# Attention on one core: where the second half of the maximum products stands in TensorE's step

## The chip, the cores and the metric

The kernel runs on one core of a Trainium2 chip. The metric is the device time of one execution in microseconds (us). A core has a TensorE (matmuls, into the eight banks of PSUM), a VectorE, a ScalarE and a GpSimd (POOL in the profile), each with its own queue that is worked off in order, and SyncE (SP), whose queue here issues most of the transfers. The engines wait for each other by semaphores.

## The reference

The model has two layers on 2048 tokens of width 128. The first multiplies the output of a gated recurrence with that of an attention block followed by a dense mixture of experts; the second has another recurrence and a routed mixture of experts. The change touches the attention of the first layer alone:

```python
q, k, v = jnp.split(qkv, 3, axis=-1)          # 16 heads of width 8, 2048 tokens
scores = jnp.einsum('bhqd,bhkd->bhqk', q, k) / jnp.sqrt(jnp.float32(dh))
attn = jax.nn.softmax(scores, axis=-1)
ctx = jnp.einsum('bhqk,bhkd->bhqd', attn, v)
```

## The kernel before, in words

The attention is worked in **blocks**: one head for 512 queries, 16 heads x 4 groups of queries = 64 blocks, group by group. A block has four **steps** (`TC`), so there are 256 (`STEPS`). Queries and keys lie as bfloat16 parts in the tile `big`; keys 0 to 1023 use rows 0 to 63 of TensorE's array and keys 1024 to 2047 rows 64 to 127.

For each step TensorE issues three kinds of work:

- **Maximum products** (`maxima_half`, line 1401). A softmax needs the maximum of each query's scores. For 128 queries, a half is two matmuls, one on each row group, into two PSUM banks; half 0 has banks of its own and half 1 too. VectorE reduces the 1024 columns of a half with one instruction (line 995, tile `mx`). A half may be written again only when VectorE has reduced the one before it in the same banks (`mx_used`). The maxima run nine steps (`LEAD`) ahead of the scores.
- **Scores** (line 1417): four matmuls of 128 keys x 512 queries, 0 and 2 on the one row group, 1 and 3 on the other. They take turns in three PSUM banks (`SLOTS`), so a score waits for the exponential of the score three before it (`exp_done`). ScalarE makes the exponentials (line 743) into one of three probability buffers, which the trace calls `ctx_sb`, `xnT` and `xn_rows` after the memory that they use.
- **Values** (`weigh_values`, line 1429): four float32 matmuls that add probabilities times values, for the step two before; they collect in one bank over a block. Once a block ScalarE copies that bank out (line 750, tile `o_sum`), between the two pairs of exponentials of a step.

After a block's last maxima VectorE joins and negates them (`neg_m`, line 1004), POOL splits them into three bfloat16 parts (lines 614 to 618), and VectorE, after the next step's maxima, turns them (line 1012). SP's queue then writes them to memory (line 473), waits for the landing and reads them back into rows of the queries (line 479), so that the score matmul subtracts the maximum. In the first twelve blocks the same queue then issues the loads of a later head's keys (line 467), and after these the store of a block's output (line 486). ScalarE's copy waits for the store of two blocks earlier.

TensorE's order in a step is written out by hand:

```python
if i + LEAD < STEPS:
    maxima_half(i + LEAD, 0)
scores_pair(i, 0)
if i >= 2:
    weigh_values(i - 2)
if i + LEAD < STEPS:
    maxima_half(i + LEAD, 1)
scores_pair(i, 1)
```

The last nine steps have no maximum products.

Of the kernel before, what the change touches and what calls it, by code (L numbers as in the profile page):

```python
# [12 lines left out]
P = 128  # L13
N = 2048
T = N // P
CH = 512
C = N // CH
TC = CH // P
# [7 lines left out]
KS = MROW + PARTS  # L26
GROUP = 64
# [5 lines left out]
STEPS = TC * BLOCKS  # L33
LEAD = 9
SLOTS = 3
# [89 lines left out]
def build(nc, x, mats, cols, rows, b2, gains, pick, tri, ones, w1, w2, w_all, out):  # L125
    with ExitStack() as ctx:  # L126
# [3 lines left out]
        def sem(name):  # L130
            return ctx.enter_context(nc.semaphore(name))
# [11 lines left out]
        q_all = big[:, 0:H * N // 2].bitcast(BF16).rearrange("p (h n) -> p h n", h=H)  # L143
        k_all = big[:, H * N // 2:H * N // 2 + H * KEYS // 2].bitcast(BF16).rearrange("p (h n) -> p h n", h=H)
# [100 lines left out]
        PS = ctx.enter_context(nc.psum_tensor("PS", [P, 8, CH], F32))  # L245
# [42 lines left out]
        s_ready = sem("s_ready")  # L288
        exp_done = sem("exp_done")
# [112 lines left out]
        SB, MB, PVB = 0, SLOTS, SLOTS + 4  # L402

        def block_of(b):

            return b // H, b % H
# [5 lines left out]
        def load_of(h):  # L412

            return next(i for i, (lo, hi) in enumerate(LOADS) if lo <= h < hi)
# [913 lines left out]
        def _(pe):  # L1328
# [51 lines left out]
            for c in range(2 * C):  # L1380
# [4 lines left out]
                at = c % 2 * P  # L1385
                first("GD", c, project(mat("gru")[:, at:at + P], xnT[:, 1:N + 1])(c // 2))

            def maxima_half(g, half):

                b, u = g // TC, g % TC  # L1390
                qc, h = block_of(b)
                if u == 0 and half == 0 and qc == 0 and h == LOADS[load_of(h)][0]:
                    i = load_of(h)
                    pe.wait_ge(q_in[i], 16 * 6 * (LOADS[i][1] - LOADS[i][0]))
                    pe.wait_ge(k_in[i], 16 * 6 * (LOADS[i][1] - LOADS[i][0]))
                if g > 0:
                    pe.wait_ge(mx_used, 2 * (g - 1) + half + 1)
                t = qc * TC + u
                for k in range(2):
                    rows_of = slice(k * GROUP, k * GROUP + MROW)  # L1400
                    mm = pe.matmul(PS[:, MB + 2 * half + k, :], q_all[rows_of, h, t * P:(t + 1) * P],  # L1401
                                   k_all[rows_of, h, half * CH:(half + 1) * CH], start=True, stop=True)
                mm.then_inc(mx_ready, 1)

            def scores_pair(i, pair):

                b, s = i // TC, i % TC
                qc, h = block_of(b)
                if s == 0 and pair == 0:
                    pe.wait_ge(m_rows, 32 * (b + 1))  # L1410
                for r in (2 * pair, 2 * pair + 1):
                    n = TC * i + r
                    rows_of = slice(r % 2 * GROUP, r % 2 * GROUP + KS)
                    at = (2 * s + pair) * P
                    if n >= SLOTS:
                        pe.wait_ge(exp_done, n - SLOTS + 1)
                    pe.matmul(PS[:, SB + n % SLOTS, :], k_all[rows_of, h, at:at + P],  # L1417
                              q_all[rows_of, h, qc * CH:(qc + 1) * CH], start=True, stop=True).then_inc(s_ready, 1)

            def weigh_values(i):  # L1420

                b, s = i // TC, i % TC
                h = block_of(b)[1]
                pe.wait_ge(exp_done, TC * (i + 1))
                if s == 0 and b > 0:
                    pe.wait_ge(o_copied, b)
                for r in range(TC):
                    at = (key_tile(s, r) * H + h) * VROW
                    mm = pe.matmul(PS[VW * r:VW * (r + 1), PVB, :], v_cols[:, at:at + VW], probs[i % SLOTS][:, r, :],  # L1429
                                   start=(s == 0), stop=(s == TC - 1))  # L1430
                mm.then_inc(pv_done, 1)
# [9 lines left out]
            for i in range(STEPS):  # L1441
                if i + LEAD < STEPS:
                    maxima_half(i + LEAD, 0)
                scores_pair(i, 0)
                if i >= 2:
                    weigh_values(i - 2)
                if i + LEAD < STEPS:
                    maxima_half(i + LEAD, 1)
                scores_pair(i, 1)
            weigh_values(STEPS - 2)  # L1450
            weigh_values(STEPS - 1)

# [4 lines left out]
            for t in range(T):  # L1457
                pe.matmul(PS[:, t // TC, t % TC * P:(t % TC + 1) * P], xcT[:, t * P:(t + 1) * P], ident,
                          start=(t % TC == 0), stop=False)
# [172 lines left out]
            for j in range(2):  # L1632
                for c in range(C):
# [6 lines left out]
                    i = j * C + c  # L1640
# [96 lines left out]
            for c in range(C):  # L1737
                pe.wait_ge(hot_act, c + 1)
                for i in range(TC):
                    at = slice((c * TC + i) * P, (c * TC + i + 1) * P)  # L1740
                    mm = pe.matmul(PS[:, C + c, i * P:(i + 1) * P], hot_wT[:, at], gains_sb[:, 2 * P:3 * P],
                                   start=True, stop=True)
# [71 lines left out]
```

## Time and profile before

| | |
|---|---|
| median of 3 runs | 1343.2 us (1339.06 to 1344.76) |
| the profiled execution | 1343.84 us, its span 1342.0 us |
| TensorE matmul busy | 1141.1 us (85%), 6018 instructions |
| VectorE busy | 949.1 us (71%) |
| ScalarE busy | 831.9 us (62%) |
| GpSimd busy | 228.5 us (17%) |
| exponentials | from 94 to 764 us of the span |

Times in the trace are us from the start of the span. In a line of the timeline, x2 means two instructions merged, and what stands in brackets is the time that the engine idled before them and what ended it. PE is TensorE's matmuls, PEld its weight loads, DVE VectorE, ACT ScalarE, SPq the transfers that SP's queue issues.

### The profile page before, as it was taken

How to read it: one execution, taken by the hardware profiler on the slowest of the kernel's cores; microseconds unless marked ns; L12 is line 12 of the kernel's file. 1: busy time of each engine (PE TensorE's matmuls, PEld its weight loads, DVE VectorE, ACT ScalarE, POOL GpSimd, SP SyncE). 2: the span in 40 equal slices, each digit the busy share in tenths (PEclk: the TensorE clock that was granted, in tenths of full speed). 3: DMA queues.
4: the chain of work that ended last, by engine and by line, in shares of the span. 5: the costliest groups of instructions: out<-in, count | busy, mean ns of one | idle time of the engine just before them, and what ended most of it. 6: DMA issues, size and time to landing. Idle time of an engine off the chain costs nothing. (4 is left out here: it accounts for less than half of the span.)

```text
span 1342.0 us, 19323 instructions
## 1 busy us (share of the span) xinstructions
PE 1141.1 (85%) x6018; PEld 442.3 (33%) x6019; DVE 949.1 (71%) x1565; ACT 831.9 (62%) x1542; POOL 228.5 (17%) x531
## 2 busy tenths in 40 slices
PE   6549888999999999999999849999999493899995
PEld 3202222222222222222222334444444443566664
DVE  3959899999999999999999143333336873366665
ACT  3518888888888888888888724333334450456562
POOL 2023341020110210102101010000000147032322
PEclk9859999999999999999999969999999696899995
DMA  5422332020101201012010165000000001111103
GB/s 166 164 72 72 91 88 58 26 69 25 35 26 34 62 26 34 26 33 61 26 34 28 42 251 213 16 16 16 16 16 1 1 18 46 27 43 38 43 27 110
DMA packets 64831, 73.61 MB, mean 55 GB/s; under 512 B 29918, under 2 KB 44678, under 8 KB 64230
## 3 DMA queue, kind: packets, MB, share of 16 engines
q1 hardware_dynamic: 53100, 57.68, 13.6%
q0 software_dynamic: 11072, 14.01, 3.7%
q8 instruction: 45, 0.74, 0.2%
q10 hardware_dynamic: 576, 0.88, 0.2%
q14 instruction: 38, 0.31, 0.1%
HBM read 42.41 MB, written 30.10 MB: 54 GB/s over the span
## 5 line engine op out<-in xcount | busy, mean ns | idle before, releaser
L995 DVE TENSOR_REDUCE mx<-PS 128x1 f32<-128x1024 f32 x512 | 610.5, 1216 | 62.5 <-PE PS L1401 59.8
L1417 PE MATMUL PS<-big 59*128 59x512 bf16 x1024 | 292.9, 382 | 69.5 <-ACT xn_rows L743 23.3
L1401 PE MATMUL PS<-big 56*128 56x512 bf16 x1024 | 203.3, 393 | 32.3 <-DMA big<-parts_dram 22.7
L743 ACT ACTIVATE ctx_sb<-PS 128x512 f32<-128x512 f32 x344 | 187.8, 605 | 34.1 <-PE PS L1417 34.1
L743 ACT ACTIVATE xn_rows<-PS 128x512 f32<-128x512 f32 x340 | 185.8, 605 | 35.3 <-PE PS L1417 35.3
L743 ACT ACTIVATE xnT<-PS 128x512 f32<-128x512 f32 x340 | 185.7, 606 | 33.6 <-PE PS L1417 33.6
L1078 DVE TENSOR_TENSOR ctx_sb<-xcT,PS 128x512 f32<-128x512 f32 x128 | 87.9, 687 | 142.1 <-PE PS L1526 78.6
L784 ACT ACTIVATE xcT<-PS,col_sb 128x512 f32<-128x512 f32 x128 | 88.1, 689 | 140.4 <-PE PS L1518 119.1
L1401 PEld LDWEIGHTS PS<-big 56*128 56x128 bf16 x1024 | 49.5, 93 | 298.0 <-issue 225.3
L1417 PEld LDWEIGHTS PS<-big 59*128 59x128 bf16 x1024 | 73.2, 94 | 217.5 <-ACT ctx_sb L743 67.3
L1518 PE MATMUL PS<-xnT,w_buf 128*128 128x512 f32 x256 | 134.5, 608 | 0.2 <-ACT xcT L784 0.2
L1526 PE MATMUL PS<-ctx_sb,w_buf 128*128 128x512 f32 x256 | 131.6, 597 | 0.2 <-DVE ctx_sb L1078 0.2
L614 POOL TENSOR_TENSOR m_cols<-neg_m,zeros 128x4 bf16<-128x4 f32 x64 | 12.7, 199 | 564.5 <-DVE neg_m L1004 552.0
L1678 PE MATMUL PS<-big,w_buf 128*128 x192 | 93.4, 610 | 2.3 <-issue 1.5
L1429 PE MATMUL PS<-ctx_sb,v_cols 128*32 128x512 f32 x688 | 92.5, 610 | 0.2 <-ACT ctx_sb L743 0.2
L1429 PE MATMUL PS<-xnT,v_cols 128*32 128x512 f32 x680 | 90.6, 605 | 0.0
L1429 PE MATMUL PS<-xn_rows,v_cols 128*32 128x512 f32 x680 | 90.6, 605 | 0.0
L1526 PEld LDWEIGHTS PS<-ctx_sb,w_buf 128*128 128x128 f32 x256 | 48.9, 192 | 63.1 <-issue 61.8
L1518 PEld LDWEIGHTS PS<-xnT,w_buf 128*128 128x128 f32 x256 | 49.3, 194 | 58.2 <-issue 56.8
L668 POOL DMA_INDIRECT yt_dram<-xnT,dest x48 | 45.9, 957 | 132.1 <-DVEq L1277 104.2
L1696 PEld LDWEIGHTS PS<-big,w_buf 128*128 128x128 f32 x384 | 49.4, 191 | 27.0 <-issue 27.0
L1696 PE MATMUL PS<-big,w_buf 128*128 x384 | 51.8, 278 | 2.4 <-ACT w_buf L879 2.4
(234 smaller groups left out, 1087.2 us busy)
## 6 DMA issues: line engine op xcount, KB each, us to landing
o_dram<-o_sum SPq DMA_DIRECT2D x64, 256.0 KB, 2.0
big<-in_w_all SPq DMA_DIRECT2D x4, 3072.0 KB, 22.3
big<-parts_dram POOLq DMA_DIRECT2D x48, 96.0 KB, 3.1
w_buf<-in_w SPq DMA_DIRECT2D x16, 256.0 KB, 2.7
xg_dram<-ctx_sb POOLq DMA_DIRECT2D x4, 780.0 KB, 7.6
gate_parts<-xg_dram SPq DMA_DIRECT2D x48, 65.0 KB, 1.8
parts_dram<-big SPq DMA_DIRECT2D x6, 512.0 KB, 3.5
big<-parts_dram SPq DMA_DIRECT2D x64, 48.0 KB
```

Of the source, the lines that this page charges most:

```text
L668: pool.indirect_dma_start(yt_dram[:, :], bass.IndirectOffsetOnAxis(ap=dest[:, k:k + 1], axis=0), y_ring[:, k, :], None).then_inc(y_out, 16)
L743: nc.scalar.activation(probs[i % SLOTS][:, r, :], PS[:, SB + n % SLOTS, :], ACT.Exp, scale=DH ** -0.5).then_inc(exp_done, 1)
L784: nc.scalar.activation(h_relu[:, f % 2, :], PS[:, HB + f % 2, :], ACT.Relu, bias=col_sb[:, bass.ds(COLS["b1"][0] + e * FT + f, 1)]).then_i ...
L995: v.tensor_reduce(mx[:, b % 2, 2 * u + half:2 * u + half + 1], PS[:, MB + 2 * half:MB + 2 * half + 2, :].rearrange("p b n -> p (b n)"), AX ...
L1078: v.tensor_tensor(h_wt[:, f, :], h_relu[:, f % 2, :], PS[:, PB + c % 2, :], ALU.mult)\
L1401: mm = pe.matmul(PS[:, MB + 2 * half + k, :], q_all[rows_of, h, t * P:(t + 1) * P], k_all[rows_of, h, half * CH:(half + 1) * CH], start=Tr ...
L1417: pe.matmul(PS[:, SB + n % SLOTS, :], k_all[rows_of, h, at:at + P], q_all[rows_of, h, qc * CH:(qc + 1) * CH], start=True, stop=True).then_ ...
L1429: mm = pe.matmul(PS[VW * r:VW * (r + 1), PVB, :], v_cols[:, at:at + VW], probs[i % SLOTS][:, r, :], start=(s == 0), stop=(s == TC - 1))
L1518: pe.matmul(PS[:, HB + f % 2, :], w1_buf[:, par, f * P:(f + 1) * P], x1T[:, c * CH:(c + 1) * CH], start=True, stop=True).then_inc(h_mm, 1)
L1526: pe.matmul(PS[:, c, :], w2_buf[:, par, f * P:(f + 1) * P], h_wt[:, f, :], start=(isinstance(e, int) and e == 0 and f == 0), stop=last and ...
L1678: mm = pe.matmul(PS[:, b + k % 2, :], xtT[:, k % 4, :], big[:, bass.ds(e * W_ALL + w, F1)], start=True, stop=True)
L1696: mm = pe.matmul(PS[:, YB + k % 2, 0:P], hidT[:, k % 2, f * P:(f + 1) * P], big[:, bass.ds(e * W_ALL + 2 * F1 + f * P, P)], start=(f == 0) ...
```

## The change

Within a step, the second half of the maximum products moves from behind the values to between score 0 and score 1. The function that issued a pair of scores issues one score now. The order is: maximum, score, maximum, score, values, score, score. The instructions themselves and their waits are the same.

```diff
--- before.py
+++ after.py
@@ -1402,20 +1402,19 @@
                                    k_all[rows_of, h, half * CH:(half + 1) * CH], start=True, stop=True)
                 mm.then_inc(mx_ready, 1)
 
-            def scores_pair(i, pair):
+            def scores(i, r):
 
                 b, s = i // TC, i % TC
                 qc, h = block_of(b)
-                if s == 0 and pair == 0:
+                if s == 0 and r == 0:
                     pe.wait_ge(m_rows, 32 * (b + 1))
-                for r in (2 * pair, 2 * pair + 1):
-                    n = TC * i + r
-                    rows_of = slice(r % 2 * GROUP, r % 2 * GROUP + KS)
-                    at = (2 * s + pair) * P
-                    if n >= SLOTS:
-                        pe.wait_ge(exp_done, n - SLOTS + 1)
-                    pe.matmul(PS[:, SB + n % SLOTS, :], k_all[rows_of, h, at:at + P],
-                              q_all[rows_of, h, qc * CH:(qc + 1) * CH], start=True, stop=True).then_inc(s_ready, 1)
+                n = TC * i + r
+                rows_of = slice(r % 2 * GROUP, r % 2 * GROUP + KS)
+                at = (2 * s + r // 2) * P
+                if n >= SLOTS:
+                    pe.wait_ge(exp_done, n - SLOTS + 1)
+                pe.matmul(PS[:, SB + n % SLOTS, :], k_all[rows_of, h, at:at + P],
+                          q_all[rows_of, h, qc * CH:(qc + 1) * CH], start=True, stop=True).then_inc(s_ready, 1)
 
             def weigh_values(i):
 
@@ -1441,12 +1440,14 @@
             for i in range(STEPS):
                 if i + LEAD < STEPS:
                     maxima_half(i + LEAD, 0)
-                scores_pair(i, 0)
+                scores(i, 0)
+                if i + LEAD < STEPS:
+                    maxima_half(i + LEAD, 1)
+                scores(i, 1)
                 if i >= 2:
                     weigh_values(i - 2)
-                if i + LEAD < STEPS:
-                    maxima_half(i + LEAD, 1)
-                scores_pair(i, 1)
+                scores(i, 2)
+                scores(i, 3)
             weigh_values(STEPS - 2)
             weigh_values(STEPS - 1)
 
```

## Rows read from the trace of the kernel before

**Rows 1.** Stage table, even part of attention: busy PE, PEld, DVE, ACT, POOL; clock; DMA.

```profile
222.60:734.30 511.70, 462.81 (x3141) 107.42 (x3144) 475.58 (x496) 430.62 (x835) 66.52 (x266) 1.00 0.12 36
```

**Rows 2.** Who waited for whom in that stretch: us in total, times, longest us.

```profile
DVE mx L995 <- PE PS L1401: 32.3, 144, 0.3
...
ACT ctx_sb L743 <- PE PS L1417: 27.0, 50, 0.5
```

**Rows 3.** Timeline around 411 us: start, us, engine, line, tile, [idle before <- releaser].

```profile
407.94 0.16 DVE L1004 TENSOR_REDUCE neg_m<-mx 128x4 f32<-128x8 f32 x1
408.02 2.50 DVE L995 TENSOR_REDUCE mx<-PS 128x1 f32<-128x1024 f32 x2
...
410.44 0.20 DVE L1012 STREAM_TRANSPOSE m_turned<-m_cols 128x32 bf16<-128x32 bf16 x1
...
410.56 1.18 DVE L995 TENSOR_REDUCE mx<-PS 128x1 f32<-128x1024 f32 x1
...
411.47 0.39 PE L1401 MATMUL PS<-big 56*128 56x512 bf16 x2
...
411.70 0.38 PE L1417 MATMUL PS<-big 59*128 59x512 bf16 x2
411.79 0.10 PEld L1401 LDWEIGHTS PS<-big 56*128 56x128 bf16 x2 [0.21 <-DVE mx L995]
411.90 2.35 DVE L995 TENSOR_REDUCE mx<-PS 128x1 f32<-128x1024 f32 x2 [0.17 <-PE PS L1401]
411.92 0.38 PE L1401 MATMUL PS<-big 56*128 56x512 bf16 x2
411.92 0.09 PEld L1417 LDWEIGHTS PS<-big 59*128 59x128 bf16 x1
...
412.11 1.09 ACT L743 ACTIVATE ctx_sb<-PS 128x512 f32<-128x512 f32 x2 [0.54 <-PE PS L1417]
412.14 0.38 PE L1417 MATMUL PS<-big 59*128 59x512 bf16 x1
...
412.77 0.39 PE L1417 MATMUL PS<-big 59*128 59x512 bf16 x1 [0.25 <-ACT ctx_sb L743]
...
413.08 1.06 PE L1429 MATMUL PS<-xn_rows,v_cols 128*32 128x512 f32 x8
...
414.08 0.39 PE L1401 MATMUL PS<-big 56*128 56x512 bf16 x2
...
414.31 0.38 PE L1417 MATMUL PS<-big 59*128 59x512 bf16 x2
```

**Rows 4.** Timeline of the last steps, which have no maximum products.

```profile
742.78 0.62 PE L1417 MATMUL PS<-big 59*128 59x512 bf16 x3
...
745.17 0.60 PE L1417 MATMUL PS<-big 59*128 59x512 bf16 x3
...
747.56 0.60 PE L1417 MATMUL PS<-big 59*128 59x512 bf16 x3
747.69 0.59 ACT L750 COPY o_sum<-PS 128x512 f32<-128x512 f32 x1
...
750.15 0.60 PE L1417 MATMUL PS<-big 59*128 59x512 bf16 x3
```

**Rows 5.** Timeline of the transfers on SP's queue in the early blocks.

```profile
126.01 0.34 SPq L473 DMA_DIRECT2D m_dram<-m_turned  x1
130.81 1.47 SPq L479 DMA_DIRECT2D big<-m_dram  x2
132.32 3.87 SPq L467 DMA_DIRECT2D big<-parts_dram  x6
...
136.70 0.42 SPq L473 DMA_DIRECT2D m_dram<-m_turned  x1
...
212.40 0.35 SPq L473 DMA_DIRECT2D m_dram<-m_turned  x1
```

**Rows 6.** Timeline: one output copy in the early blocks.

```profile
141.17 0.59 ACT L750 COPY o_sum<-PS 128x512 f32<-128x512 f32 x1 [1.21 <-DMA o_dram<-o_sum]
```

## The prediction

> **What bounds the kernel now.** I read the stage table first, then the list of waits, then the timeline of two consecutive steps, and last the timeline of the final steps, where one part of the work is missing. In the even part of the attention loop no engine is full: in 511.7 us TensorE is busy 463, VectorE 476 and ScalarE 431, at a granted clock of 1.00 (2.4 GHz) [rows 1]. The list of waits says who waits there: VectorE's maxima for TensorE's maximum products (32.3 us, 144 times), and ScalarE's exponentials for TensorE's scores (27.0 us in one of three such rows, one for each probability buffer) [rows 2]. So both readers of PSUM wait for TensorE, which itself is not full. That is a loop of waits, and the timeline shows it [rows 3].
>
> I name the parts of a step: M0 and M1 are the two maximum halves, S0 to S3 the scores, V the values, and T the start of the pair S2, S3. One turn is 411.70 to 414.31, 2.61 us, and it closes like this:
> - S2 at 411.70; its exponential starts at 412.11; S1 of the next step needs the bank that S2 filled, so it starts at 412.77 with "ACT" as its releaser: 1.07 after S2.
> - V at 413.08: 0.31 after S1. The next product at 414.08: 1.00 after V. That product is M1.
> - S2 at 414.31: 0.23 after M1. Sum 1.07 + 0.31 + 1.00 + 0.23 = 2.61.
>
> So M1 stands inside the loop, between V and S2, while ScalarE idles 0.54 [rows 3]. Inside the 1.07 TensorE has only S2, S3 (0.22), M0 (0.22) and S0, and then it waits.
>
> **The change, part by part.** No instruction, transfer or semaphore is added or removed; M1 goes from behind V to between S0 and S1, and with it V and the pair S2, S3 close up. Nothing moves on SP's or POOL's queue.
>
> *Out of the loop.* S2 now follows V, so the loop is 1.07 + 0.31 + 1.00 = 2.38. The last nine steps have no maximum products, and their order S0, S1, V, S2, S3 is the new order without M0 and M1: they measure it. 742.78 to 745.17 is 2.39; in the step in which ScalarE also copies an output (747.69), 747.56 to 750.15 is 2.59, because the copy holds S2's exponential back [rows 4]. Three of the one and one of the other make a block (four steps) of 3 x 2.39 + 2.59 = 9.76. Before it is 4 x 2.61 = 10.44; there the copy fits into ScalarE's idle time.
>
> *Into the gap.* From T: M0 at 0.22, S0 at 0.44, M1 at 0.66, S1 at 0.88. S1 may not start before 1.07, so 0.19 are left. No row has a maximum between two scores. The nearest is M0 followed by S0, 0.22 [rows 3]. At the low end the second half of M1 runs beside S0 on the other half of the rows, and M1 costs nothing. At the high end each new neighbour costs what S1 to V costs, 0.31, and S1 could start at 1.06: still under 1.07. I take 0.22.
>
> The Trainium skill ("TensorE: Matmul & The Clock Gate", Part 3, The mechanism) has weight loads overlap a running matmul only where the row group differs, and M1's first half shares S0's rows, S1 those of M1's second half. By that rule two loads of 0.10 would show and S1 come at 1.08, 0.04 a block or 2 us in all. The trace disagrees: S0's load starts at 411.92, together with M0 which has the same rows, and S0 follows M0 by 0.22 [rows 3]. I leave it out.
>
> *The wait that now stands in front.* M1 waits until VectorE has read the last M1. Queued behind it on TensorE are S1, V, S2, S3, and behind those ScalarE's exponentials, the output copy and SP's store of it. So VectorE's timing has to be followed. From rows 3: a reduction starts 0.43 after its product (411.47 to 411.90); two take 2.35, 1.18 each; the reduction that ends at 410.56 + 1.18 = 411.74 lets the weights of the next product load at 411.79 and its matmul run at 411.92, so 0.18 at most from release to product, 0.05 at least. I take 0.18. In a plain step the first reduction starts at T + 0.65, the second ends at T + 3.01, which is T' + 0.62 in the next step; M1 then starts at 0.62 + 0.18 = 0.80, S1 could at 1.02, under 1.07. VectorE has 0.03 to spare: it is nearly full.
>
> Once a block VectorE also negates and turns the maxima. From 407.94 to 411.74 it does three reductions, the negation and the turn: 3.80 - 3 x 1.18 = 0.26, about 0.15 and 0.11 [rows 3]. The negation follows the maxima nine steps ahead of the copy step, so it falls right behind the long 2.59 step, in which VectorE has gained 0.20; it fits there. The turn comes one step later: first reduction at 0.73, M1 still at 0.80, the second ends at 0.70 of the next step. There M1 starts at 0.88, S1 at 1.10: 0.03 late. The step after that is the long one, and VectorE catches up. **Block: 9.76 + 0.03 = 9.79; I take 9.80**, which is 0.64 under 10.44. VectorE's own sum, 8 x 1.18 + 0.26 = 9.70, lies below that.
>
> *Where it does not count.* At the start the heads' keys are loaded, and SP's queue has its own round: write of the turned maxima 126.01, landed and read back from 130.81, six key loads from 132.32, an output store, the next write at 136.70: 10.69 without a pause [rows 5]. ScalarE's copy waits 1.21 for the store of two blocks earlier [rows 6]. From write to write, 126.01 to 212.40 is eight blocks of 10.80 [rows 5], so here SP and not TensorE sets the pace, and the change can give only 8 x 0.11 = 0.9. The two blocks ahead of these I let gain 0.64 each, 1.3, an estimate, since SP has few stores to do yet.
>
> *Sum.* The maxima written at 212.40 are those of block 12, turned after the 53rd of 256 steps. 203 steps of maxima are left, 50.75 blocks x 0.64 = 32.5. With 0.9 and 1.3: 34.7 us. SP's round without key loads, 10.69 - 3.87 = 6.8, is well under 9.80, so SP does not hold it there. The last nine steps and all stages behind attention move forward unchanged. The profiled execution took 1343.84, so 1309.1; it lies 0.6 above the median of the runs, 1343.2, so **1309**. Ends: with 9.76 everywhere and the key stretch gaining as much, (50.75 + 10) x 0.68 = 41.3, 1302; with none in the key stretch and nothing of VectorE's extras shared with the long step, 0.26 less its spare 4 x 0.03 is 0.14, a block of 9.90, 50.75 x 0.54 = 27.4, 1316.
>
> **Rivals.**
> *VectorE sets the pace through M1's wait.* Two reductions between the negation and the turn take 2.50, 1.25 each [rows 3]. If that holds for all eight, the negation included, the block is 10.0 and the gain 50.75 x 0.44 = 22.3: 1321. For it: VectorE has only 0.03 a step to spare, and a late release now holds S1, V and S2 too. Today M0's weights wait for VectorE and S0 starts only behind M0. The Trainium skill ("TensorE: Matmul & The Clock Gate", Part 3, The mechanism) states it as strict program order of matmuls, and the trace agrees: S0 never passes the waiting M0. Against it: pairs without extras take 2.35.
>
> *No change.* If something else than the order held the step (SP's round beyond the key loads, or a reader), it would stay at 2.61: 1343. For it: the first blocks are already of that kind [rows 5, 6]. Against it: the final steps run at 2.39 with the same SP [rows 4].
>
> *Slower.* M1 is written while VectorE reads the other half, and now scores are written close around it. If this lengthens the reductions, M1's wait passes it on to every step. The block is 8r + 0.26; with r over 1.27 it is longer than 10.44. At 1.33 it is 10.90, 50.75 x 0.46 = 23 more: 1366. Against it: reductions run beside maxima, scores and values today and take 1.18 to 1.25 [rows 3].
>
> **How the numbers follow.** Forecast 0.66, VectorE's pace 0.26, no change 0.05, slower 0.03. The range takes the forecast's ends and VectorE's case: 1302 to 1322. A measurement of this kernel tells about 0.5%, 6.7 us, from no change; the first two cases are over it, so faster 0.92, same 0.05, slower 0.03.
>
> **What would show it.** In the profile after: steps of 2.39, and 2.59 where ScalarE copies; S2 released by nothing, 1.00 after V; ScalarE's idle time per step down by M1's 0.23, from 0.54 to about 0.31; VectorE's waits for maximum products nearly gone in the even part; M1's weights waiting for VectorE in most steps; S1 still released by ScalarE. SP's writes stay about 10.7 apart until the keys are in. It is wrong if S1's releaser turns to be VectorE by way of M1 in most steps, if the reductions lengthen, or if the even part stays at 10.44 a block.

## The result, and the profile after

The changed kernel takes 1307.55 us (median of 4 runs, 1304.74 to 1309.84) against 1343.62 before (4 runs, with one more than the table above): a ratio of 0.9737, 95% interval 0.9722 to 0.9752. The forecast was 1309. The profiled execution took 1309.84, 34.0 us less than the one before.

First VectorE's maxima, from the page of the changed kernel: busy time and mean ns of one, then the idle time before them.

```profile
L995 DVE TENSOR_REDUCE mx<-PS 128x1 f32<-128x1024 f32 x512 | 599.5, 1214 | 33.6 <-PE PS L1401 26.0
```

VectorE idled 33.6 us before its maxima; the same row of the page before has 62.5 us, and a mean of 1216 ns. The stage table for the even part, in the columns of [rows 1]:

```profile
222.00:705.00 483.00, 470.63 (x3168) 109.97 (x3168) 474.72 (x498) 432.88 (x842) 66.47 (x266) 1.00 0.13 39
```

TensorE is busy 471 of 483 us and VectorE 475: two engines are now nearly full, at the same granted clock of 1.00. The list of waits of that stretch:

```profile
PEld PS L1401 <- DVE mx L995: 57.3, 149, 0.6
...
ACT ctx_sb L743 <- PE PS L1416: 16.3, 50, 0.4
```

VectorE's waits for maximum products, 32.3 us in [rows 2], have no row any more. In their place the weights of the maximum products wait for VectorE, 149 times in some 198 steps. ScalarE's wait of 27.0 us [rows 2] is 16.3.

The timeline answers to [rows 3]. The starts of the pair S2, S3 are 401.42, 404.01, 406.40, 408.79 and 411.18:

```profile
401.42 0.39 PE L1416 MATMUL PS<-big 59*128 59x512 bf16 x2
...
401.55 0.59 ACT L750 COPY o_sum<-PS 128x512 f32<-128x512 f32 x1
...
404.01 0.39 PE L1416 MATMUL PS<-big 59*128 59x512 bf16 x2
...
404.73 2.36 DVE L995 TENSOR_REDUCE mx<-PS 128x1 f32<-128x1024 f32 x2
...
406.40 0.39 PE L1416 MATMUL PS<-big 59*128 59x512 bf16 x2
...
407.12 7.06 DVE L995 TENSOR_REDUCE mx<-PS 128x1 f32<-128x1024 f32 x6
407.14 0.10 PEld L1401 LDWEIGHTS PS<-big 56*128 56x128 bf16 x2 [0.41 <-DVE mx L995]
407.14 0.39 PE L1401 MATMUL PS<-big 56*128 56x512 bf16 x2
...
407.47 0.09 PEld L1416 LDWEIGHTS PS<-big 59*128 59x128 bf16 x1 [0.24 <-ACT ctx_sb L743]
...
407.79 1.07 PE L1428 MATMUL PS<-xn_rows,v_cols 128*32 128x512 f32 x8
...
408.79 0.10 PEld L1416 LDWEIGHTS PS<-big 59*128 59x128 bf16 x2 [0.84 <-ACT xnT L743]
...
409.21 1.08 ACT L743 ACTIVATE xnT<-PS 128x512 f32<-128x512 f32 x2 [0.33 <-PE PS L1416]
...
411.18 0.39 PE L1416 MATMUL PS<-big 59*128 59x512 bf16 x2
```

The step in which ScalarE copies (401.55) takes 2.59, the others 2.39, so a block is 9.76, as in the final steps of before [rows 4]. S2 follows V by 1.00 (407.79 to 408.79), ScalarE idles 0.33 instead of 0.54, and VectorE does six reductions in 7.06 without a pause. M1's weights wait for VectorE until 407.14, 0.74 after S2. S1's weights load at 407.47, 1.07 after S2, and it is ScalarE that releases them, not M1. The weights of S2 carry ScalarE as releaser too (0.84), but the exponential that freed its bank is the second of the two that ran from 406.82 to 407.90; what S2 really follows is V.

Last SP's queue in the key stretch, the blocks in which it also issues key loads, to set beside [rows 5]:

```profile
124.25 0.34 SPq L473 DMA_DIRECT2D m_dram<-m_turned  x1
...
212.74 0.35 SPq L473 DMA_DIRECT2D m_dram<-m_turned  x1
```

From 124.25 to 212.74 are eight blocks of 11.06, where before they took 10.80: here the change gave nothing. How long ScalarE's copies waited for a store in that stretch (124 to 213 us), first in the kernel before, then in the changed one:

```profile
ACT o_sum L750 <- DMA o_dram<-o_sum: 3.2, 5, 1.2
```

```profile
ACT o_sum L750 <- DMA o_dram<-o_sum: 7.4, 6, 2.2
```

The last turns of maxima, before and after:

```profile
743.44 0.21 DVE L1012 STREAM_TRANSPOSE m_turned<-m_cols 128x32 bf16<-128x32 bf16 x1 [1.43 <-POOL m_cols L618]
```

```profile
708.79 0.21 DVE L1012 STREAM_TRANSPOSE m_turned<-m_cols 128x32 bf16<-128x32 bf16 x1 [1.42 <-POOL m_cols L618]
```

Where the time went, by four marks in the two profiles (before, after): block 4's maxima written at 126.01 and 124.25, 1.8 gained; block 12's at 212.40 and 212.74, so these and 0.3 more are lost again; the last turn of maxima at 743.4 and 708.8, which makes the even part 35.0 shorter; the end of the span at 1342.0 and 1308.0, which leaves 0.6 lost after attention. SP's write can lag: block 12's comes 1.03 after VectorE's turn in the changed kernel (turn at 211.71) and 0.23 after it before (212.17). From turn to turn the even part is 34.2 shorter, and 0.5 are gained ahead of it.

### The profile page after: what moved, and what is told of

It is laid out like the page before. It is cut to its first block and busy times, and to the rows that moved or that the text cites. A ratio compares the mean times of both kernels' runs of the same rounds, so it can differ in the third digit from the quotient of the medians.

```text
span 1308.0 us, 19323 instructions
## 1 busy us (share of the span) xinstructions
PE 1150.4 (88%) x6018; PEld 446.4 (34%) x6019; DVE 942.9 (72%) x1565; ACT 829.7 (63%) x1542; POOL 228.7 (17%) x531
## 5 line engine op out<-in xcount | busy, mean ns | idle before, releaser
L995 DVE TENSOR_REDUCE mx<-PS 128x1 f32<-128x1024 f32 x512 | 599.5, 1214 | 33.6 <-PE PS L1401 26.0
L1416 PE MATMUL PS<-big 59*128 59x512 bf16 x1024 | 296.8, 388 | 28.4 <-ACT xn_rows L743 10.4
L1401 PE MATMUL PS<-big 56*128 56x512 bf16 x1024 | 207.3, 394 | 31.9 <-DMA big<-parts_dram 22.4
L1679 PE MATMUL PS<-big,w_buf 128*128 x192 | 93.6, 612 | 2.2 <-issue 1.5
L654 POOL TENSOR_SCALAR ctx_sb<-xn_rows,rms 128x128 f32<-128x128 f32 x8 | 4.7, 595 | 282.3 <-DVE rms L1141 282.3
## 6 DMA issues: line engine op xcount, KB each, us to landing
big<-in_w_all SPq DMA_DIRECT2D x4, 3072.0 KB, 22.6
```

Of the source, the lines that this page charges most:

```text
L995: v.tensor_reduce(mx[:, b % 2, 2 * u + half:2 * u + half + 1], PS[:, MB + 2 * half:MB + 2 * half + 2, :].rearrange("p b n -> p (b n)"), AX ...
L1679: mm = pe.matmul(PS[:, b + k % 2, :], xtT[:, k % 4, :], big[:, bass.ds(e * W_ALL + w, F1)], start=True, stop=True)
```

## The experiments

Three questions were open. Is it the loop that the second half left, or that it reaches VectorE earlier? What sets the 9.76? What took the gain in the key stretch? All ratios are to runs of the kernel before on the same chip, with 95% intervals. The kernel before had medians of 1341.2 to 1343.6 us in these groups of runs, so times of different groups are compared by their ratios, or by marks in the traces.

### The half just ahead of the values

```diff
-    if i + LEAD < STEPS:
-        maxima_half(i + LEAD, 1)
     scores(i, 1)
+    if i + LEAD < STEPS:
+        maxima_half(i + LEAD, 1)
     if i >= 2:
         weigh_values(i - 2)
```

> Order of the kernel before, but the second maximum half stands just ahead of the values, behind score 1 (maximum, score, score, maximum, values, two scores). Theory (the loop score 2 - exponential - score 1 - values - score 2 sets the step, and whatever stands between score 1 and score 2 adds to it): the half is still inside the loop, so steps of 2.61 us, blocks of 10.44, 1343 us, no gain. Rival (VectorE wanted the half earlier, and that is what the change gave): it comes 1.0 us earlier here too, blocks of 9.76, 1308 us.

Measured: 1351.84 us, ratio 1.007 (1.0043 to 1.0097), 0.7% slower than before. The timeline:

```profile
404.57 0.39 PE L1416 MATMUL PS<-big 59*128 59x512 bf16 x2
...
405.65 0.39 PE L1416 MATMUL PS<-big 59*128 59x512 bf16 x1 [0.25 <-ACT xn_rows L743]
405.65 0.60 PE L1401 MATMUL PS<-big 56*128 56x512 bf16 x2
...
406.18 1.06 PE L1428 MATMUL PS<-xnT,v_cols 128*32 128x512 f32 x8
...
407.18 0.39 PE L1416 MATMUL PS<-big 59*128 59x512 bf16 x2
...
407.32 0.58 ACT L750 COPY o_sum<-PS 128x512 f32<-128x512 f32 x1 [0.25 <-PE PS L1428]
...
407.80 1.09 ACT L743 ACTIVATE ctx_sb<-PS 128x512 f32<-128x512 f32 x2
...
409.99 0.39 PE L1416 MATMUL PS<-big 59*128 59x512 bf16 x2
```

M1 starts with S1 and V follows 0.53 after, so the loop is 1.08 + 0.53 + 1.00 = 2.61 as before: the half comes to VectorE earlier and nothing is won. The rival falls. The 10 us on top were not expected. They are the copy: the step with it is 407.18 to 409.99, 2.81. In the order before, M1 stood between V and S2, and the copy (which waits for V) ran beside it. In the kernel before, in the step of S2 at 414.31 [rows 3]:

```profile
414.22 0.59 ACT L750 COPY o_sum<-PS 128x512 f32<-128x512 f32 x1
...
414.72 1.09 ACT L743 ACTIVATE xnT<-PS 128x512 f32<-128x512 f32 x2
```

There the exponential starts 0.41 after S2, as in the other steps. Here S2 follows V at once, and its exponential waits for the copy: 0.62 after S2 (407.18 to 407.80). 50.75 blocks x 0.2 = 10 us. So the half's old place had a use: it covered the copy.

### Both halves in the loop

```diff
-    if i + LEAD < STEPS:
-        maxima_half(i + LEAD, 0)
     scores(i, 0)
-    if i + LEAD < STEPS:
-        maxima_half(i + LEAD, 1)
     scores(i, 1)
     if i >= 2:
         weigh_values(i - 2)
+    if i + LEAD < STEPS:
+        maxima_half(i + LEAD, 0)
+    if i + LEAD < STEPS:
+        maxima_half(i + LEAD, 1)
     scores(i, 2)
```

> Both maximum halves between the values and score 2. Theory (loop): 1.07 + 0.31 + 1.00 + 2 x 0.23 = 2.84 us a step, 11.36 a block, 50.75 blocks x 0.92 = 47 us over the kernel before: 1390 us. Rival (only the place of the second half counts): as before, 1343 us.

Measured: 1393.83 us, ratio 1.038 (1.0345 to 1.0415). The scores S2, S3 and S0 of two steps:

```profile
404.31 0.59 PE L1416 MATMUL PS<-big 59*128 59x512 bf16 x3
...
407.13 0.59 PE L1416 MATMUL PS<-big 59*128 59x512 bf16 x3
```

The step is 404.31 to 407.13, 2.82: each half in the loop adds 0.22, whichever half it is. The three orders 2.39, 2.61 and 2.82 lie on a line: what stands between V and S2 costs its full 0.22. The total is 52 us over the kernel before, 5 more than expected. A block takes 11.30, so the even part makes 50.75 x 0.86 = 44 of them; most of the rest lies ahead of it, where block 12's maxima are written at 223.34 instead of 212.40.

### Both halves ahead of the scores

```diff
     if i + LEAD < STEPS:
         maxima_half(i + LEAD, 0)
+        maxima_half(i + LEAD, 1)
     scores(i, 0)
-    if i + LEAD < STEPS:
-        maxima_half(i + LEAD, 1)
     scores(i, 1)
```

> Both maximum halves ahead of score 0 (maximum, maximum, score, score, values, two scores): as in the changed kernel nothing is added between score 1 and score 2, but now two scores stand behind the second half's wait for VectorE. In the changed kernel that half starts 0.67 to 0.74 us after score 2; two scores behind it come to 1.11 to 1.18, over the 1.07 that the exponential allows. Theory (the loop, and the wait counts as soon as it reaches past 1.07): about 0.2 us a block more than the changed kernel, 1315 to 1320 us. Rival 1 (only the loop counts): 1308 us. Rival 2 (a late release costs 0.18 us each time): 1330 to 1335 us.

Measured: 1309.04 us, ratio 0.9758 (0.9736 to 0.9781), the same as the changed kernel. Here my expectation fell, and rival 1 held:

```profile
403.47 0.39 PE L1416 MATMUL PS<-big 59*128 59x512 bf16 x2
...
404.21 0.10 PEld L1401 LDWEIGHTS PS<-big 56*128 56x128 bf16 x2 [0.62 <-DVE mx L995]
...
404.44 0.49 PE L1416 MATMUL PS<-big 59*128 59x512 bf16 x2
404.54 0.09 PEld L1416 LDWEIGHTS PS<-big 59*128 59x128 bf16 x1 [0.17 <-ACT ctx_sb L743]
...
405.86 0.39 PE L1416 MATMUL PS<-big 59*128 59x512 bf16 x2
```

M1 waits for VectorE until 404.21, 0.74 after S2, as expected. But S0 and S1 do not follow each other by 0.22: S0 starts at 404.44 and S1's weights load at 404.54, as soon as ScalarE releases it. They use different halves of the rows and run side by side, so S1 is 1.07 after S2 and the step 2.39. The wait for VectorE has more room than I had counted.

### What sets 9.76: VectorE or the loop

VectorE's work is cut to half the columns:

```diff
-    PS[:, MB + 2 * half:MB + 2 * half + 2, :].rearrange("p b n -> p (b n)"),
+    PS[:, MB + 2 * half:MB + 2 * half + 1, :].rearrange("p b n -> p (b n)"),
```

> The changed kernel with VectorE's work halved: the maxima are taken over 512 of each half's 1024 columns, the rest is left out. Theory (the loop alone gives 9.76 a block): 1307 us as the changed kernel, VectorE waiting for the products again. Rival (VectorE sets the pace since the change, through the second half's wait): blocks under 9.5, 1295 us or less.

Measured: 1303.97 us, ratio 0.9723 (0.9704 to 0.9741).

```profile
400.39 0.20 DVE L1012 STREAM_TRANSPOSE m_turned<-m_cols 128x32 bf16<-128x32 bf16 x1
...
403.89 1.29 DVE L995 TENSOR_REDUCE mx<-PS 128x1 f32<-128x512 f32 x2 [1.10 <-PE PS L1401]
...
410.15 0.20 DVE L1012 STREAM_TRANSPOSE m_turned<-m_cols 128x32 bf16<-128x32 bf16 x1
```

From turn to turn 400.39 to 410.15, 9.76 again, with VectorE idle 1.10 in a step. So the loop alone gives 9.76, and VectorE through M1's wait adds nothing. What the run gains on the changed kernel in its profile comes ahead of the even part: block 4's maxima are written at 121.02 instead of 124.25, block 12's at 206.93 instead of 212.74.

Then the loop is cut instead. The first try hardly shortened it:

```diff
-    for r in range(TC):
+    for r in range(TC) if s in (0, TC - 1) else (TC - 1,):
```

> The changed kernel with a shorter loop: in the two middle steps of each block three of the four value matmuls are left out. Theory (loop and VectorE are level now: 9.76 and 9.70 a block): with the loop shorter in half of the steps, VectorE's 8 x 1.18 + 0.26 = 9.70 is left, 50.75 x 0.06 = 3 us less than the changed kernel: 1304 to 1305 us, and VectorE's maxima without a pause. Rival (the loop alone sets the pace, VectorE has room): the two steps fall to what ScalarE needs, about 1.94, the block to 8.9, 1264 us.

Measured: 1305.30 us, ratio 0.9729 (0.9707 to 0.9751). The loop is nearly as long as before:

```profile
400.99 1.04 PE L1428 MATMUL PS<-xnT,v_cols 128*32 128x512 f32 x2
...
401.97 0.39 PE L1416 MATMUL PS<-big 59*128 59x512 bf16 x2
```

One value matmul (two records) takes as long as four: 0.98 from V to S2 instead of 1.00. The four write different quarters of the partitions and run side by side. A block takes 9.72 from turn to turn (most blocks of the even part), 2 x 0.02 less than 9.76, which is just what the loop lost in two of four steps. So the run with the reductions halved as well stayed there too, and its blocks take 9.72 again:

> Both at once: three of four value matmuls left out in the two middle steps of each block, and the maxima over half of the columns. Theory (two bounds, level): only now the block falls, to 2 x 2.39 + 2 x 1.94 + 0.2 = 8.9, 50.75 x 0.86 = 44 us less than the changed kernel: about 1264 us. If only one of the two were a bound, the run that removes that one alone would be as fast as this one.

Measured: 1302.14 us, ratio 0.9699 (0.9680 to 0.9718). A shorter loop needs fewer columns:

```diff
-    mm = pe.matmul(PS[VW * r:VW * (r + 1), PVB, :], v_cols[:, at:at + VW], probs[i % SLOTS][:, r, :],
+    w = CH if s in (0, TC - 1) else P
+    mm = pe.matmul(PS[VW * r:VW * (r + 1), PVB, 0:w], v_cols[:, at:at + VW], probs[i % SLOTS][:, r, 0:w],
```

> The changed kernel with a loop that is really shorter: in the two middle steps of each block the value matmuls take 128 of the 512 columns, the rest is left out (leaving out three of the four matmuls did not shorten it, because the four run side by side). The values then take some 0.3 instead of 1.00 us. Theory (loop and VectorE are nearly level in the changed kernel): VectorE is left, 8 x 1.18 + 0.26 = 9.70 a block, 1304 us, as with three matmuls left out. Rival (the loop alone, VectorE has room): the two steps fall to ScalarE's 1.94, the block to 8.9, 1264 us.

Measured: 1305.89 us, ratio 0.9722 (0.9685 to 0.9759).

```profile
403.31 0.43 PE L1429 MATMUL PS<-xnT,v_cols 128*32 128x128 f32 x8
...
403.67 0.69 PE L1416 MATMUL PS<-big 59*128 59x512 bf16 x2
...
405.04 6.91 DVE L995 TENSOR_REDUCE mx<-PS 128x1 f32<-128x1024 f32 x6
```

V now takes 0.36 to the next score, and VectorE sets the pace: six reductions in 6.91, 1.15 each, and 9.61 from turn to turn in most blocks. The even part is 6.8 us shorter than in the changed kernel (213.02 to 702.3 against 212.74 to 708.8), but 3.0 of it are lost again after the last turn of maxima. There TensorE's clock fell: from 705 to 730 us, in the last steps, the granted clock was 0.60 and then 0.50 (1.2 GHz), where the changed kernel's last steps had 1.00 (2.4 GHz). One stretch of 5 us, in the columns of [rows 1]:

```profile
710.00:715.00 5.00, 4.47 (x24) 0.73 (x16) 0.00 (x0) 3.18 (x7) 0.00 (x0) 0.50 0.00 0
```

From the last turn to the last output copy it takes 26.9 us, 22.6 in the changed kernel. So this run's total says less about the loop than its blocks do. With VectorE's work halved as well:

> The same with the maxima over half of the columns, so that VectorE has room. Theory: now the two middle steps fall to about 1.94, the block to 2 x 2.39 + 2 x 1.94 + 0.2 = 8.9, 50.75 x 0.86 = 44 us under the changed kernel: about 1264 us. If it stays at 1302 us, a third bound near 9.7 a block was overlooked.

Measured: 1262.39 us, ratio 0.9408 (0.9364 to 0.9451). From turn to turn:

```profile
399.27 0.20 DVE L1012 STREAM_TRANSPOSE m_turned<-m_cols 128x32 bf16<-128x32 bf16 x1
...
408.17 0.20 DVE L1012 STREAM_TRANSPOSE m_turned<-m_cols 128x32 bf16<-128x32 bf16 x1
```

8.90 a block, as expected. Only the two cuts together let the block fall; the loop alone leaves 9.76, VectorE alone 9.61. So in the changed kernel the loop sets the pace, and VectorE's own lies 0.15 a block under it.

### What took the gain in the key stretch

The loads of the later heads' keys go to POOL's queue:

```diff
 # SP
-    if EARLY + b < len(LOADS):
-        load_keys(EARLY + b)
...
 # POOL
+    pool.wait_ge(parts_out[1], 16 * PARTS)
...
     if EARLY + b < len(LOADS):
         load_queries(pool, EARLY + b)
+        load_keys(pool, EARLY + b)
```

> The changed kernel, with the loads of the later heads' keys issued on POOL's queue instead of SP's. Theory (in the key stretch SP's round, 11.06 us a block, sets the pace because it issues six loads of 3.87 us in each): SP's round falls to about 7, the blocks there go to 9.76, eight blocks x 1.3 = 10 us less: 1297 us. Rival (the transfers' own landing, not SP's issuing, sets the pace there): 1305 to 1308 us.

Measured: 1300.12 us, ratio 0.9691 (0.9667 to 0.9714). SP's writes of the maxima of blocks 4 and 12:

```profile
125.61 0.33 SPq L474 DMA_DIRECT2D m_dram<-m_turned  x1
...
203.70 0.33 SPq L474 DMA_DIRECT2D m_dram<-m_turned  x1
```

78.09 us, 9.76 a block, 10.4 less than in the changed kernel. But block 4 comes 1.4 later (125.61 against 124.25), and between the medians it is 7.4, so the total stays 3 us above what I expected. With the same edit in the old order:

> The kernel before with the later keys' loads on POOL's queue. Theory (in the first blocks SP's round set 10.80 a block already before the change): they go to 10.44, eight blocks x 0.36 = 3 us less than before, 1339 to 1341 us, against 10 us in the changed kernel: the loads on SP are what took the change's gain there. Rival (SP became the bound only with the change): no difference to the kernel before.

Measured: 1340.51 us, ratio 0.9990 (0.9981 to 1.0000). The turns of eight blocks:

```profile
128.75 0.20 DVE L1013 STREAM_TRANSPOSE m_turned<-m_cols 128x32 bf16<-128x32 bf16 x1
...
212.21 0.20 DVE L1013 STREAM_TRANSPOSE m_turned<-m_cols 128x32 bf16<-128x32 bf16 x1
```

83.46, 10.43 a block: TensorE's own pace. So the key loads on SP held these blocks already before the change, by 0.36 each. The 3 us expected in the total did not come: the two medians differ by 0.7 us, too little to be told from nothing. With this edit block 4's maxima are written at 128.99 instead of 126.01, so what the eight blocks gain is lost ahead of them; why the edit delays the first blocks was not followed.

The smallest edit moves only the store:

```diff
+    if b >= 3:
+        store_output(b - 3)
     if EARLY + b < len(LOADS):
         load_keys(EARLY + b)
     if b >= 3:
-        store_output(b - 3)
...
```

> The changed kernel with SP's store of an output moved ahead of the key loads in the same round, nothing else. Theory (SP's whole round, about 10.9 us, sets the pace in the key stretch): the round is as long as before, only the copy may run up to 3.9 us further behind, so at most 4 us less: 1303 to 1307 us. Rival (only the store's place behind the loads holds ScalarE's copy): the stretch goes to 9.76 a block, 1297 to 1299 us.

Measured: 1299.96 us, ratio 0.9680 (0.9640 to 0.9720). SP's queue:

```profile
121.50 0.35 SPq L473 DMA_DIRECT2D m_dram<-m_turned  x1
...
204.39 0.35 SPq L473 DMA_DIRECT2D m_dram<-m_turned  x1
```

Neither theory held as it was put. SP's round falls a little, to (204.39 - 121.50) / 8 = 10.36, and is still over 9.76. But ScalarE's copies come at 9.76 for the first part of the stretch:

```profile
135.34 0.59 ACT L751 COPY o_sum<-PS 128x512 f32<-128x512 f32 x1
...
174.39 0.59 ACT L751 COPY o_sum<-PS 128x512 f32<-128x512 f32 x1
...
195.77 0.59 ACT L751 COPY o_sum<-PS 128x512 f32<-128x512 f32 x1 [0.81 <-DMA o_dram<-o_sum]
```

The first two are four blocks apart, 39.05 us: the store is out before the loads, and ScalarE runs ahead of SP. Then SP's longer round catches up: the next two blocks take 10.42 and 10.96, and the copy at 195.77 waits for a store again. So the length of SP's round and the place of the store in it act together. By ratio either edit is some 0.5% under the changed kernel, the intervals just apart.

## Why the prediction was right

- **The loop out of S2, exponential, S1, V** was right: 2.39 and 2.59 a step, 9.76 a block, taken from the final steps; the orders with one and two halves in the loop show it from the other side.
- **M1 in the gap** cost nothing, as forecast, though one size was off. The 0.18 from release to product was too long: the reductions that started at 404.73 end at 407.09, and M1's weights load and its matmul both start at 407.14, 0.05 later, the low end that the prediction had named. In the step after the turn M1 starts at 409.49, 0.70 after S2, where 0.88 was forecast. So the 0.03 of that step did not occur, and a block is 9.76, not 9.80. The run with both halves ahead shows still more room, since there scores 0 and 1 run side by side.
- **The even part** was mis-sized by that: 32.5 forecast, 35.0 measured by SP's writes and 34.2 from turn to turn; 50.75 x 0.68 = 34.5 is what 9.76 gives.
- **The key stretch** was the weakest term. The two blocks ahead of it gained 1.8 where 1.3 was forecast; the eight blocks, forecast to gain 0.9, lost 2.1 by SP's writes and 1.3 by VectorE's turns. That SP's queue limits this stretch was right, as the run with the keys on POOL shows, but the reading of its round was not. The round of 10.69 [rows 5] was taken for all, and it is the one without a pause: before eight of the nine writes of blocks 4 to 12 SP issued nothing for 0.2 to 1.1 us, and only in the changed kernel does it go on at once (after 0.1 at most, blocks 5 to 11).
- **SP's round** is not of fixed length either, since the landing of the maxima is part of it: in this stretch its median is 4.3 us before and 5.0 after. Why it grew was not tried; POOL's loads of queries go out in the same time. What holds the blocks is mostly the copy's wait for a store that stands behind the loads (3.2 us before, 7.4 after), as the run with the store moved shows.
- **The total** came out so near 1309 in part by luck: the even part gained 1.7 to 2.5 more than forecast, and the key stretch about as much less.
- **VectorE's pace** as a rival was near: VectorE's own pace, 9.61 a block with the short values, lies just under the loop's 9.76. It took no time because its reductions come at 1.18 without a pause and not at the 1.25 of the rows around the negation; right behind the negation, two take 2.36 now (404.73). **Slower** did not occur: the reductions have a mean of 1214 ns after, 1216 before.

The marks named in the prediction appeared but for two: SP's writes are 11.06 apart, not 10.7, and the profile does name a releaser for S2, ScalarE, though that exponential was done before V ended.

## What to carry to other kernels

When two readers wait for an engine that is not full, follow one buffer around its loop of waits: what an in-order engine issues between two events of that loop costs its full time in each turn (here 0.22 us for each half), and what stands in a gap where the engine waits anyway costs nothing, as long as its own wait ends inside the gap. Before moving work out of the loop, look at what it covered there (here another engine's copy), and take the pace of the loop without it from steps in which the trace already shows it missing. A stretch that another queue paces keeps its pace, and may move a little the wrong way.

## What the runs showed that was not expected

- Four float32 value matmuls on four quarters of the output partitions take 1.00 us from the first to the next score, one alone 0.98.
- Two scores on different halves of the rows start 0.10 apart after a maximum, not 0.22 (both halves ahead).
- A reduction over PSUM of 128x1024 takes 1.22 us by itself, and reductions in a row come every 1.15 to 1.18 us; over half the columns one takes 0.68.
- With shorter values, the last steps, which have no maximum products, ran at a granted clock of 0.50 where the changed kernel's ran at 1.00.
